# Reordered closing steps of a two-layer SSM and mixture-of-experts kernel: earlier normalization, a split product, fewer scatters between powers

**Trace summary.** How to read it: one execution, slowest core, us unless ns; L and a number is a source line. 1 busy time by engine, 2 the same in 40 slices (tenths; PEclk the granted TensorE clock), 3 DMA queues, 4 the chain that set the end, 5 groups by cost and what they waited for, 6 DMA issues and landing times.

```text
span 1565.4 us, 34406 instructions
## 1 busy us (share of the span) xinstructions
PE 1447.3 (92%) x11142; PEld 1235.1 (79%) x11144; DVE 1061.7 (68%) x2605; ACT 634.9 (41%) x1442; POOL 849.8 (54%) x789
## 2 busy tenths in 40 slices
PE   6788899999999989998639999999999999999996
PEld 6677888777777766666428899889988989988995
DVE  5665112257777667888777777869786786977763
ACT  4855113346666557776423222322322332232231
POOL 2117776446666633777744645555564555646432
PEclk8999669999999999999869999999999999999998
DMA  6623759965555544667386534353442434345310
GB/s 189 232 88 107 215 155 279 239 196 166 194 183 177 182 160 152 229 210 225 134 236 153 114 72 112 72 102 78 103 97 63 90 81 116 81 98 116 69 47 36
DMA packets 233761, 220.95 MB, mean 141 GB/s; under 512 B 111564, under 2 KB 191572, under 8 KB 233640
## 3 DMA queue, kind: packets, MB, share of 16 engines
q1 hardware_dynamic: 188360, 118.63, 30.1%
q0 software_dynamic: 41168, 100.43, 19.9%
q10 hardware_dynamic: 4112, 0.26, 0.2%
HBM read 133.14 MB, written 87.84 MB: 141 GB/s over the span
## 4 chain that ended last, share of the span: by engine, by line
PE 51%; DVE 8%; issue 2%; ACT 1%; DMA 0%; POOL 0%; DVEq 0%; SPq 0%; ACTq 0%; POOLq 0%
PE bank L1419 23%; PE bank L1406 23%; DVE xn L1847 2%; PE bank L1312 1%; PE bank L1307 1%; DVE yb L1858 1%; DVE est L1818 1%; PE bank L1295 1%; DVE yb L1873 1%; PE bank L1321 1%; PE bank L1360 1%; DMA yl<-expert_rows 0%; PE bank L1286 0%; DVE oh L1888 0%; DVE qa L1885 0%
## 5 line engine op out<-in xcount | busy, mean ns | idle before, releaser
L994 ACT ACTIVATE hf<-bank,b1c 128x512 f32<-128x512 f32 x256 | 176.3, 689 | 448.6 <-PE bank L1406 356.2
L1419 PE MATMUL bank<-w2h,hTl 128*128 128x256 f32 x1024 | 290.4, 284 | 0.0
L1419 PE MATMUL bank<-w2l,hTh 128*128 128x256 f32 x1024 | 290.3, 284 | 0.0
L1419 PE MATMUL bank<-w2h,hTh 128*128 128x256 f32 x1024 | 290.3, 284 | 0.0
L2008 DVE TENSOR_TENSOR hTl<-hf,hTh 128x512 fp32r<-128x512 f32 x256 | 238.8, 933 | 8.8
L706 POOL DMA_INDIRECT out_dram<-fp,idxu x128 | 132.3, 1034 | 187.5 <-DVEq L2024 156.1
L698 POOL DMA_INDIRECT fp<-out_dram,idxu x128 | 144.0, 1125 | 161.6 <-issue 99.8
L1406 PE MATMUL bank<-fTh,w1h 128*128 128x512 f32 x512 | 206.3, 403 | 27.0 <-DVE fTl L1999 24.8
L1406 PE MATMUL bank<-fTl,w1h 128*128 128x512 f32 x512 | 203.7, 398 | 0.0
L608 POOL DMA_INDIRECT expert_rows<-ey,eidx x136 | 143.7, 1057 | 109.3 <-DVE ey L1774 72.3
L1406 PE MATMUL bank<-fTh,w1l 128*128 128x512 f32 x512 | 202.6, 396 | 0.0
(11 more groups left out here) (299 smaller groups left out, 2604.9 us busy)
## 6 DMA issues: line engine op xcount, KB each, us to landing
er<-dispatched SPq DMA_DIRECT2D x34, 518.0 KB
th<-conv_kernels SPq DMA_DIRECT2D x32, 512.0 KB, 5.8
yl<-expert_rows SPq DMA_DIRECT2D x16, 1024.0 KB, 7.7
fq<-dispatched SPq DMA_DIRECT2D x128, 128.0 KB, 3.8
turned_rows<-xt SPq DMA_DIRECT2D x32, 256.0 KB, 2.4
xr<-in_L_attn_x_dram SPq DMA_DIRECT2D x16, 512.0 KB, 4.0
out_dram<-yb SPq DMA_DIRECT2D x8, 1024.0 KB, 7.0
wr<-in_L_ffn_w_dram POOLq DMA_DIRECT2D x14, 512.0 KB, 6.8
```

The source lines that it names most:

```text
L994: nc.scalar.activation(hf[:, j % 2, :], bank[2 + j % 2][:, :], ACT.Relu, bias=b1c[:, ds(e, 1), j]).then_inc(sem("hf"), 1)
L1419: last = nc.tensor.matmul(o, x, y[r][:, j, :], start=(j == 0 and i == 0 and a % 2 == 0), stop=(j == HK - 1 and i == 2), skip_group_check=True)
```

**Old kernel.**

| | before |
|---|---|
| median of three runs | 1564.04 us |
| the profiled execution's own time | 1567.04 us |
| span of the profiled execution | 1565.4 us |
| TensorE busy | 1447.3 us (92%) |
| VectorE busy | 1061.7 us (68%) |
| GpSimd busy | 849.8 us (54%) |
| ScalarE busy | 634.9 us (41%) |

**Computes.**

```python
x = L0_attn_x                                   # 8 x 1024 x 256, so 8192 tokens
xn = layernorm(x)
# layer 0: state-space scan, layernorm, gelu, W_out; and a routed FFN (8 experts, top 2) plus a shared expert
x = x + L0_attn(xn, ...) + L0_ffn(xn, ...)
xn = layernorm(x)
# layer 1: softmax over an axis of length 1, so every weight is 1 ...
logits = xn @ wg; topi, topv = top_k(softmax(logits), 2)
pos = place of each token in its expert's list  # all first choices, then all second choices
valid = pos < 2048                              # capacity
h = relu(xn_of_expert @ w1 + b1); y = h @ w2 + b2   # 8 experts, 256 -> 1024 -> 256
x = x + L1_attn(xn, ...) + sum(gate * y)
```

**Patch.** In the end steps, `shift` comes ahead of `end_choose`, and in step 0 the first half of the next step's expert rows is added after the statistics. One of the eight products of `end_out` of the next step is put between `end_logits` and `end_lx`. GpSimd issues 3 or 5 scatters after a power where it issued up to 6, so 7 or 9 lie between two powers. In the tail, the last rows are transposed ahead of the last but one ranks, seven of eight attention products follow the last ranks or come just before them in a new order, all attention sums of VectorE follow the last slots, and the low part of the first expert's second weights is made after the first block's `low`.

```diff
@@ -645,11 +645,12 @@
 
             out = ready = 0
             for n in range(2 * NB):
-                ready += sum(2 * units[u][1] for u in ending(n - 2))
+                came = sum(2 * units[u][1] for u in ending(n - 2))
+                ready += came
                 early = min(ready, out + 4)
                 put1(out, early)
                 pows(n)
-                out = min(ready, early + 6)
+                out = min(ready, early + (3 if came > 8 else 5))
                 put1(early, out)
             put1(out, 2 * NT)
 
@@ -1298,12 +1299,15 @@
             def out_bank(a):
                 return bank[4 + a // 2][:, (a % 2) * D:(a % 2 + 1) * D]
 
-            def end_out(n):
-                pe.wait_ge(sem("gT4"), n * 2 + 2)
-                if n:
-                    pe.wait_ge(sem("x1_sum"), n)
+            def end_out(n, part):
+                if part == 0:
+                    pe.wait_ge(sem("gT4"), n * 2 + 2)
+                    if n:
+                        pe.wait_ge(sem("x1_sum"), n)
                 for a in range(4):
                     for k in range(DK):
+                        if (a == 0 and k == 0) != (part == 0):
+                            continue
                         nc.tensor.matmul(out_bank(a), gT4[:, k, a * P:(a + 1) * P], woT[:, k, :], start=(k == 0 and a % 2 == 0), stop=False, skip_group_check=True)
 
             def end_shared(n):
@@ -1367,7 +1371,9 @@
             end_gu(0)
             for n in range(2 * NB):
                 more = n + 1 < 2 * NB
-                end_out(n)
+                if n < 2:
+                    end_out(n, 0)
+                end_out(n, 1)
                 if more:
                     end_zT(n + 1)
                 for u in ending(n - 2):
@@ -1381,16 +1387,18 @@
                     end_gu(n + 1)
                 if n:
                     end_logits(n - 1)
+                    if more:
+                        end_out(n + 1, 0)
                     end_lx(n - 1)
             n = 2 * NB - 1
+            end_rows(n, 0)
             end_ranks(NU - 2)
-            end_att(0, 2)
-            end_rows(n, 0)
             end_rows(n, 1)
             end_logits(n)
             end_lx(n)
-            end_att(2, NB - 1)
+            end_att(0, 1)
             end_ranks(NU - 1)
+            end_att(1, NB - 1)
             end_att(NB - 1, NB)
 
 
@@ -1936,26 +1944,28 @@
                 more = n + 1 < 2 * NB
                 for u in ending(n - 2):
                     end_slots(u)
-                if more:
+                if more and n:
                     end_experts(n + 1, 0)
                 end_sum(n)
                 stats(n)
+                if not n:
+                    end_experts(1, 0)
+                    shift(0)
                 if more:
                     end_experts(n + 1, 1)
                 else:
                     end_tokens(0, NB - 1)
+                if n:
+                    shift(n)
                 for u in ending(n - 1):
                     end_choose(u)
-                shift(n)
                 if more:
                     end_hidden(n + 1)
             end_slots(NU - 2)
-            for b in range(2):
-                end_attention(b)
             end_tokens(NB - 1, NB)
             end_choose(NU - 1)
             end_slots(NU - 1)
-            for b in range(2, NB - 2):
+            for b in range(NB - 2):
                 end_attention(b)
 
             tq3 = tq1[:, :].rearrange("p (e t) -> p e t", e=E)
@@ -1970,9 +1980,8 @@
             for b in range(NB - 2, NB):
                 end_attention(b)
 
-            for k, (hi, lo, raw) in enumerate(((w1h0, w1l0, w1_raw), (w2h0, w2l0, w2_raw))):
-                dve.wait_ge(sem("w_high"), k + 1)
-                v.tensor_tensor(lo[:, :, :], raw[:, :, :], hi[:, :, :], ALU.subtract).then_inc(sem("w_split"), 2)
+            dve.wait_ge(sem("w_high"), 1)
+            v.tensor_tensor(w1l0[:, :, :], w1_raw[:, :, :], w1h0[:, :, :], ALU.subtract).then_inc(sem("w_split"), 2)
 
             dve.sem_inc(sem("h_lo"), 2)
             dve.sem_inc(sem("fy_free"), 2)
@@ -2033,6 +2042,8 @@
 
             dve.wait_ge(sem("batch0_out"), 16)
             low(0, 0, 16, 0)
+            dve.wait_ge(sem("w_high"), 2)
+            v.tensor_tensor(w2l0[:, :, :], w2_raw[:, :, :], w2h0[:, :, :], ALU.subtract).then_inc(sem("w_split"), 2)
             first = (HK + 4 + 8)
             for r in range(2):
                 for jb in range(4):
```

**Outcome.** Run time stayed within half a per cent, down by 0.26%.

The changed kernel takes 1558.41 us (median of 20 runs, 1554.01 to 1564.06), the kernel before 1562.64 us in its 20 runs: a ratio of 0.9974, 95% interval 0.9964 to 0.9985, so 4.1 us faster, between 2.3 and 5.6. The forecast was 1554 us, 10 us faster.

The account below looks back on a forecast made before the run. Expert blocks were taken as TensorE-bound and untouched, early choosing steps as chained through VectorE's choice, late steps as VectorE-bound. Gains 5 + 2.5 + 4, about 11 us, less 1 for jitter, gave 1554 us, range 1546 to 1562.

Parts of the forecast that it names:

- by the list of VectorE's work in the tail, the first block starts 4 us earlier: Tail: VectorE's waits and the 2.29 us low part leave its path, so the first expert block starts about 4 us earlier.
- last 16 scatters run without a break: Tail, GpSimd: its 4.30 us wait for the last slots disappears, so its last 16 scatters run without a break.
- strongest way to no gain: Late power holds VectorE's choice about 1.2 us a pair; four stores delay first rows 4 us; about 1562 us; no own chance.
- The moved low part: Tail: the 2.29 us low part of the second weights leaves VectorE's path ahead of the first block.
- The early steps' 5 us: Steps before about 705 us: up to 1.6 us a pair over four or five pairs, counted as 5 us.
- The late steps: End steps at 13.9 us, bound by VectorE, whose sum starts without idle time: a new order frees nothing.
- Step 0: First end step: gains about 1 us.
- The last step: Step 15, the last end step: has less VectorE work and gains about 1.5 us.
- three terms: 5 us in early steps, 2.5 for steps 15 and 0, 4 in the tail; sum put at about 11 us.
- the 1 us that it took off for jitter: Whole kernel: 1 us subtracted from the gain of about 11 us for jitter, giving 1554 us.

**Why the prediction was wrong.**

The forecast was 10 us faster; 4.1 us (2.3 to 5.6) was measured. The main cause is the tail: its new order was to start the first expert block 4 us earlier, and instead the block's first rows start to load 2.2 us later than before, because the new scatter counts leave 26 scatters behind the last power where the old ones left 20, so that the last one is issued 33.0 us after that power instead of 30.4. Times after the last power of the end steps in us, from one profile of each kernel:

| kernel | scatters left | last scatter issued | first rows start to load | VectorE's own work done | first rows transposed | ratio of times |
|---|---|---|---|---|---|---|
| before | 20 | 30.4 | 35.4 | 40.7 | 40.7 | 1 |
| changed | 26 | 33.0 | 37.6 | 36.3 | 44.5 | 0.9974 |
| changed, second weights' low part early again | 26 | 32.9 | 37.5 | 38.8 | 42.8 | 0.9976 |
| changed, old counts in the last five steps | 20 | 26.8 | 33.6 | 36.5 | 38.7 | 0.9956 |
| changed, old order of the tail | 26 | 32.9 | 35.9 | 39.0 | 41.2 | 0.9956 |
| changed, old order and old counts there | 20 | 30.8 | 35.0 | 38.9 | 40.2 | 0.9966 |

The intervals of the last five ratios overlap; what separates these kernels is their traces.

**The step that failed: by the list of VectorE's work in the tail, the first block starts 4 us earlier.** The list did get shorter by that much: it is done 36.3 us after the last power, where it was done after 40.7. But the block needs its rows, and these come on a second path, from the last scatter through the loads, that the forecast put at nothing. Before, VectorE went from its last products (w1l, w2l) to the transposes of the rows (yb L1985) without a wait, as its chain of waits shows:

```profile
794.81 8.88 DVE yb L1873 x4
...
809.79 2.20 DVE w1l L1975
811.99 2.09 DVE w2l L1975
814.14 0.72 DVE yb L1985
```

The loads of those rows started 35.4 us after the power. As kernels that wait for the rows mostly took 5.1 to 5.3 us from there to the transposes, the second path must have ended at about the same time as VectorE's list (an estimate): shortening the list alone had almost nothing to win. In the changed kernel VectorE waits 8.11 us for the rows.

The second path was to get shorter too, as GpSimd's "last 16 scatters run without a break". That took the number of scatters from the trace of before. The diff held the right one: from step 11 on 64 scatters come due, 16 of them behind the last step; the new counts issue 38 of the 64 ahead of the last power, where the old ones issued 44. GpSimd indeed ran without a break, but through 26 scatters at 1.265 us. With the old counts put back in the last five steps alone, the first rows loaded 4.1 us sooner after the last power than in the changed kernel.

**The rival that was named and priced at 4 us came in small part.** The forecast's strongest way to no gain had two halves. One, that the power comes late and holds VectorE's choice back, did not happen: VectorE waits 0.16 us for it. (With the old counts in all steps it did: 2.1 us of wait, pairs of 27.7 to 27.9 us, and 1570.66 us in all.) The other was that the four 1 MB residual stores, now issued close together, delay the first rows. These are the DMA's share and rate in three stretches of the tail (each line: stretch, then its length, busy time of TensorE, its weight loads, VectorE, ScalarE and GpSimd, granted clock, DMA share, GB/s) in the kernel before, whose last power starts at 773.45 us:

```profile
783.00:793.00 10.00, 8.65 (x50) 6.58 (x50) 6.07 (x21) 6.39 (x10) 5.86 (x7) 0.83 0.92 301
793.00:800.00 7.00, 0.00 (x0) 0.00 (x0) 6.64 (x13) 0.00 (x0) 3.84 (x4) 0.72 0.38 125
800.00:808.00 8.00, 0.00 (x0) 0.00 (x0) 7.83 (x10) 0.00 (x0) 3.84 (x4) 0.50 0.89 288
```

The same stretches of the clock in the changed kernel, whose last power starts at 763.35 us, so that each lies 10 us later in its tail:

```profile
783.00:793.00 10.00, 0.00 (x0) 0.00 (x0) 9.83 (x11) 0.00 (x0) 7.56 (x9) 0.53 1.03 329
793.00:800.00 7.00, 0.00 (x0) 0.00 (x0) 6.68 (x3) 0.00 (x0) 3.38 (x4) 0.50 0.95 313
800.00:808.00 8.00, 0.00 (x0) 0.00 (x0) 0.20 (x1) 0.00 (x0) 2.36 (x2) 0.50 0.78 126
```

Before, two stores were out early and the engines had a gap (0.38) between the pairs, 20 to 27 us after the power. In the changed kernel they are full from 20 to 30 us after it and nearly full until the last scatter is out, which then takes 4.64 us until the loads can start. With the old order of the tail, and 26 scatters too, it took 2.93 us, and the loads start 1.7 us sooner. That is what the stores cost, not 4 us; and against the kernel before they cost nothing, as its last scatter, behind the second pair of stores, took 4.99 us. So the two halves of the change work against each other: with 26 scatters left the first rows come sooner with the old order, with 20 sooner with the new one. Old counts in the last five steps, with the new order, took 1554.75 us (0.9956); even there the first rows came 2.0 us sooner after the last power than before and not 4, since the last scatter then waited 6.75 us behind the stores.

**The moved low part was counted as time off VectorE's path.** It left VectorE's list, but that list was not the path any more: VectorE waited 8.11 us for the first rows in the changed kernel, and still 4.04 us with the product put back ahead of them, at a time of 1558.31 us, where the changed kernel takes 1558.41.

**The early steps' 5 us were read from the wrong wait.** The forecast saw a gain of up to 1.6 us in each pair of steps: 1.2 by starting the normalization earlier in the step that chooses experts, the rest by filling TensorE's waits. A pair went from 24.55 to 24.21 us, and up to the sum of step 10 the gain is 2.3 us. The timeline of a pair before, VectorE's three sums and TensorE's transposes in the choosing step:

```profile
640.01 1.29 DVE L1858 TENSOR_TENSOR yb<-xn,bank 128x512 f32<-128x512 f32 x2
...
649.88 1.28 DVE L1858 TENSOR_TENSOR yb<-xn,bank 128x512 f32<-128x512 f32 x2 [1.75 <-PE bank L1312]
...
660.24 0.66 PE L1321 MATMUL bank<-ident,xn 128*128 128x128 f32 x4 [0.63 <-ACT xn L907]
...
664.56 1.28 DVE L1858 TENSOR_TENSOR yb<-xn,bank 128x512 f32<-128x512 f32 x2
```

The three sums of a pair in the changed kernel:

```profile
631.88 1.28 DVE L1866 TENSOR_TENSOR yb<-xn,bank 128x512 f32<-128x512 f32 x2
...
641.24 1.28 DVE L1866 TENSOR_TENSOR yb<-xn,bank 128x512 f32<-128x512 f32 x2 [1.24 <-PE bank L1316]
...
656.09 1.28 DVE L1866 TENSOR_TENSOR yb<-xn,bank 128x512 f32<-128x512 f32 x2
```

The choosing step, the second of each pair, is bound by VectorE's own list: the next sum starts without idle time, 14.68 us after the last one before and 14.85 after. The choice that left the chain of the normalization stays in that list, so moving it wins nothing there, and TensorE's wait ahead of the transposes was 0.63 us, not 1.2. All of the gain came in the other step (9.87 to 9.36 us), whose sum waits for TensorE's shared product: 1.75 us before, 1.24 after. There is no more room on GpSimd's side either: the power of the choosing step now ends at 646.69 us, when VectorE's rows do (646.58), so one more scatter of 1.265 us ahead of it would hold the shift back.

**What held.** The late steps, bound by VectorE (14.0 us each, where the forecast said 13.9), gained nothing (0.1 us over four steps). Step 0 gained 1.6 us where 1 was forecast. The last step gained 0.4 where 1.5 was, but 1.2 in each of the two other profiles with the same steps. Steps together: about 4.4 us in this profile, 5.5 and 5.3 in those two, where 7.5 was forecast. The forecast's three terms add to 11.5 us, which it put at about 11, and the 1 us that it took off for jitter rests on no row.

What stays open: from the first shared product to the first expert product the profile of the changed kernel is only 0.7 us shorter than before, and 3.4 us shorter with the low part put back, whose time is the same; 4.1 us in the median lies a little beyond both. Of the 2.7 us between these two profiles 1.6 lie in the landing of the first loads (6.8 and 5.3 us) and 0.7 in the last step, and with one profile each it isn't shown that this is chance. That the early steps are bound as told here is read from the traces; no run tests it by itself.

**What to carry to other kernels.**

When the list of the engine on the path gets shorter, ask which second path ends at the same point, and how much later it may end: VectorE was done 4.4 us sooner here and then waited 8.1 us for rows. Where a limit on work between two events is lowered, count through to the end how much is left over there, from the code, not from the old trace: 7 or 9 scatters instead of 10 between two of the last powers left 6 more (7.6 us) behind the last one. Before crediting an earlier start, look in each step whether the next event waits for it: the choosing step ran VectorE's list from end to end, and the wait that could be won lay in the other step. And moving work behind a point also moves the transfers that it releases; ask what else needs the DMA engines then.

**What the runs showed of the hardware.**

How long a scatter of 128 rows takes from its issue until the transfers that wait for it can start went with how busy the DMA engines were in that time: 2.85 and 2.93 us in the two kernels where their share was 0.43 and 0.50, 4.2 to 5.0 us in the four with 0.64 to 0.76, and 6.75 and 7.0 us in the two with a full share (1.03), where the residual stores of another queue were still at work. The Trainium skill (DMA: Bandwidth & Descriptors, section "Queues, rings and completion order") says that a DMA's semaphore increment lands only after every earlier write from the same DMA engine, across its queues. The landings agree with that, but full engines alone could lengthen them too, and no run separates the two.

In the 8 us in which the changed kernel loaded its first rows the engines were 78% busy at 126 GB/s, where stores and scatters moved 329 GB/s at full share. And the same instructions ahead of the end steps took between 561.5 and 570.3 us in eight profiles, more than the whole effect of the change.
